# A deeper ring of gathered rows, later announcements and 8-column line edges in a two-layer graph network kernel

## The chip, the cores and the metric

The kernel runs on one core of one Trainium2 chip, as one launch. The metric is the device time of that launch in microseconds (us). A core has the engines PE (TensorE, matmuls, with its weight loads shown apart as PEld), DVE (VectorE), ACT (ScalarE), POOL (GpSimd) and SP (SyncE, which here only issues DMAs). POOL also issues the indirect DMAs that gather table rows by index; the page shows each as one DMA_INDIRECT of POOL.

## What is computed

A graph has 12,500 nodes with 256 features and 200,000 edges sorted by their destination. A graph attention layer (8 heads of 32 features) is followed by a two-step graph convolution block (256 to 128 to 64 features) with batch norms and a final dense layer. Cut to what matters here:

```
h = relu(layernorm(x)); h_ = (h @ W.T).reshape(n, 8, 32)
alpha = <h_[src], a_src> + <h_[dst], a_dst> + sum(relu(edge_attr @ edge_W.T + edge_b) * h_[dst])
alpha = leaky(alpha, 0.2)
ex = exp(alpha - segment_max(alpha, dst)[dst])
attn = ex / segment_sum(ex, dst)[dst]
x = x + segment_sum(h_[src] * attn, dst) + bias
h = relu(layernorm(x))
x = x + relu(cat(h, bn_relu(gcn(h)), bn_relu(gcn(gcn(h)))) @ Wfc + bfc)
```

## The kernel before

The phases run one after the other with a barrier between them: `units_phase` (index tables), `node_phase` (the product with W, split into bf16 parts), `gat_phase` (attention over all edges), `mid_phase`, `conv_phase` c1, `turn1_phase`, `conv_phase` c2 and `turn2_phase`.

Edges are taken in 782 **pairs** of 256. A **unit** is a pair seen by one destination tile of 128 nodes; a pair that crosses a tile's edge is two units, which makes 879 of them. `gat_phase` takes 8 units (`UL`) in a **slot**, so there are 110 slots (`UITERS`), and is a software pipeline over them: in the time of slot t, PE, DVE and ACT work out the scores of slot t, the running maxima and exponentials of slot t-1, and the weighted sums of slot t-2.

Within a slot the 16 columns of scores are handled in 8 quanta (`quantum`, `dot`); on PE, quanta 4 and 5 of a slot stand behind `lines`, quanta 6 and 7 behind `carries`. The edge attributes of a slot come as two halves, `att[0]` for quanta 0 to 3 and `att[1]` for quanta 4 to 7.

POOL gathers the source rows. A **block** is 2 pairs (`PB`), so 4 indirect DMAs (`PC`) of 128 rows with 272 floats each; there are 391 blocks, and 1564 gathers. They go into the ring `G` of `NB` = 10 blocks, which is 20 pairs. `fill` is one block: it waits until the slot in the ring is free (`wg_done`: DVE has made the last weighted product `wg` out of what lies there), issues the gathers, and ahead of the last one calls `announce` for the block before, which waits until that block's four gathers have landed and then counts `rows_ready` up. Every 8 blocks POOL loads registers from `free_row` (`load_frees`).

ACT's `source` waits on `rows_ready` and copies the 16 source scores of a unit into `ssrc`; the last of a slot's eight is needed by PE's `close`. DVE's `weigh` uses the rows two slots later and so frees them. A pair thus stays in the ring from its gather, over `source`, to `weigh` some two slots later.

SP issues the other loads in one fixed order per slot (`load`): `nodes` (rows of `h_parts`), `local_ids`, `sum_lists`, `attrs(x, 0)`, more `nodes`, then `score_lists`, which waits for `diff_done` (DVE's `tops` of the slot before, since it overwrites `flags`), the last `nodes`, and `attrs(x, 1)`. The indices of the gathers come in groups of `IG` = 16 blocks (`group`), 5 of which are held.

`lines` on PE turns the first and last maxima of each chunk into rows, with `head_of` as weights: a 128 by 128 float32 tile of which only the first 8 columns are not zero.

`conv_phase` (twice) uses the same `NB` for its own ring of gathered rows: 1564 gathers each, announced and released by SP.

Of the kernel before, what the change touches and what calls it, by code (L numbers as in the profile page):

```python
# [27 lines left out]
P = 128  # L28
NODES, FEAT, EDGES = 12500, 256, 200000
HEADS, HDIM = 8, 32  # L30
F1, F2 = 128, 64
TILES = -(-NODES // P)
# [14 lines left out]
PAIRS = -(-EDGES // PAIR)  # L47
UQ = -(-(PAIRS + TILES - 1) // P)
UL = 8
CH = 2 * UL  # L50
UITERS = -(-(PAIRS + TILES - 1) // UL)
UNITS = UQ * P
# [2 lines left out]
UREST = EDGES - UFULL * UEPP  # L55
PB = 2
PC = 2 * PB
NB = 10
BLOCKS = -(-PAIRS // PB)
USED = 2 * UL  # L60
IG = 16
IR = 5
READY = NB + IG * (IR - 1)
LINE = 1 + CH
NX, NH, NT, NO, NP = 4, 2, 4, 4, 4
# [41 lines left out]
def gnn(nc, A, out):  # L107
# [8 lines left out]
    def end_phase():  # L116

        nc.clear_and_free_semaphores(in_phase)
        nc.all_engine_barrier()
        in_phase.clear()  # L120
# [27 lines left out]
    def sb(ctx, name, shape, dt=F32):  # L148
        return ctx.enter_context(nc.sbuf_tensor(name, shape, dt))
# [4 lines left out]
    with top:  # L154
        iota_row = sb(top, "iota_row", [P, P])
        part_id = sb(top, "part_id", [P, 1])
        ident = sb(top, "ident", [P, P])
        const = (iota_row, part_id, ident)

        units_phase(nc, sb, ps, sem, held, A, const, pair_rows, attr_pairs, enc_parts, lists)  # L160
        end_phase()
        node_phase(nc, sb, ps, sem, pair, held, A, const, gat_table, h_parts)
        end_phase()
        with ExitStack() as ctx:
            dinv = sb(ctx, "dinv", [P, TILES])
            x1_norm = [sb(ctx, f"x1_{n}", [P, TILES]) for n in ("scale", "shift")]
            y1_norm = sb(ctx, "y1_norm", [P, 2])
            acc1 = sb(ctx, "acc1", [P, TILES, F1])
            acc = sb(ctx, "acc", [P, TILES, WROW])
            flat1, flat = (t[:, :, :].rearrange("p t c -> p (t c)") for t in (acc1, acc))  # L170
            acc2 = flat1[:, 0:TILES * F2].rearrange("p (t c) -> p t c", c=F2)
            y2 = flat1[:, TILES * F2:].rearrange("p (t c) -> p t c", c=P)
            z = flat[:, 0:TILES * FEAT].rearrange("p (t c) -> p t c", c=FEAT)
            y1 = flat[:, TILES * (FEAT - F1):TILES * FEAT].rearrange("p (t c) -> p t c", c=F1)
            gat_phase(nc, sb, ps, sem, pair, held, A, const, acc, flat1, gat_table, h_parts, enc_parts, lists)
            end_phase()
            mid_phase(nc, sb, ps, sem, pair, held, A, const, acc, acc1, dinv, x1_norm, x1_rows, conv1_table)
            end_phase()
            conv_phase(nc, sb, ps, sem, pair, held, const, lists, "c1", F1, acc1, conv1_table, flat)
            end_phase()  # L180
            turn1_phase(nc, sb, ps, sem, held, A, const, acc1, y1, y1_norm, acc2, dinv, conv2_table)
            end_phase()
            with ExitStack() as ctx2:
                fc = FirstColumns(nc, sb, ps, sem, pair, held, A, const, ctx2, y1, y1_norm, x1_norm, x1_rows, z)
                conv_phase(nc, sb, ps, sem, pair, held, const, lists, "c2", F2, acc2, conv2_table, flat1[:, TILES * F2:], fc)
            end_phase()
            turn2_phase(nc, sb, ps, sem, held, A, const, acc2, y2, z, dinv, x1_rows, out)
            end_phase()
# [577 lines left out]
def gat_phase(nc, sb, ps, sem, pair, held, A, const, acc, work, gat_table, h_parts, enc_parts, lists):  # L766
# [16 lines left out]
    with ExitStack() as ctx:  # L783
        def from_work(n):
            here = from_work.at
            from_work.at += n
            return work[:, here:here + n]

        from_work.at = 0
        G = from_work(NS * PROWS)  # L790
        enc = [from_work(W2) for _ in range(2)]
        both = from_work(2 * P)
        over, alpha = both[:, 0:P], both[:, P:2 * P]
        free_f = enc[0][0:1, 0:BLOCKS]
        dstr = enc[1][0:1, 0:UITERS]
        assert from_work.at <= TILES * F1
# [1 line left out]
        prod = [sb(ctx, f"ga_prod{r}", [P, W2])[:, :] for r in range(QD)]  # L798
        scans = sb(ctx, "ga_scans", [P, 2 * P + 2])
        f, g = scans[:, 1:P + 1], scans[:, P + 2:2 * P + 2]  # L800
        t1 = sb(ctx, "ga_t1", [P, P])
        t2 = sb(ctx, "ga_t2", [P, P])
        ex = sb(ctx, "ga_ex", [P, P])
        wg = [sb(ctx, f"ga_wg{r}", [P, 2, WROW]) for r in range(2)]
        hr = sb(ctx, "ga_h", [P, UL, PARTS, FEAT], BF16)
# [10 lines left out]
        stab = [sb(ctx, f"ga_stab{u}", [1, UL], I32) for u in range(2)]  # L816
        line = [sb(ctx, f"ga_line{u}", [P, 2 * LINE]) for u in range(2)]
        ends = sb(ctx, "ga_ends", [P, LINE + CH])
        picked = sb(ctx, "ga_picked", [P, 2, CH])
        carry = sb(ctx, "ga_carry", [P, 2])  # L820
        head_of = sb(ctx, "ga_head_of", [P, P])
        of_head = sb(ctx, "ga_of_head", [P, P])
        chunk_of = sb(ctx, "ga_chunk_of", [P, CH])
        idx = sb(ctx, "ga_idx", [P, IR * IG * PC], I32)
# [3 lines left out]
        mask = sb(ctx, "ga_mask", [P, 2 * LANES])  # L828
        ssrc = sb(ctx, "ga_ssrc", [P, P])
        grow = sb(ctx, "ga_grow", [P, P], BF16)  # L830
        grow_f = sb(ctx, "ga_grow_f", [CH, P])
        ones = sb(ctx, "ga_ones", [1, P])
        here = sb(ctx, "ga_here", [P, UITERS])
        z = sb(ctx, "ga_z", [HEADS, 1])
        ef = sb(ctx, "ga_ef", [P, P])
# [5 lines left out]
        raw_p = ps(ctx, "ga_raw", [P, 512])  # L841
        soft_p = ps(ctx, "ga_soft", [P, 512])
        raw, back = raw_p[:, 0:P], soft_p[:, 256:256 + P]
        line_p = soft_p[:, 0:LINE + CH]
        carry_p = soft_p[:, 64:64 + 2 * CH]
        fac_p = soft_p[:, 128:128 + HEADS]
        turn_p = soft_p[:, 160:160 + CH + HEADS]
# [59 lines left out]
        with nc.Block() as block:  # L907
            @block.sync
            def _(sp):
                def group(g):  # L910

                    if not isinstance(g, int) or g:
                        sp.wait_ge(idx_in, 16 * g)
                        take_waits(sp, held)
                    sp.dma_start(idx[:, bass.ds(g % IR * (IG * PC), IG * PC)], src_cols[:, bass.ds(g * (IG * PC), IG * PC)]).then_inc(idx_in, 16)

# [79 lines left out]
                group(0)  # L996
                sp.wait_ge(s_ones, 4)
                load(Slot(0, 0), True)
                group(1)
                for a in range(1, 4):  # L1000
                    load(Slot(0, a), True)
                many = (UITERS - 4) // UNROLL
                with sp.Fori(0, many) as i:
                    for k in range(UNROLL):
                        load(Slot(i, 4 + k), True)
                        if k % 4 == 1:
                            g = 2 * i + k // 4
                            sp.wait_ge(rows_ready, IG * g + NB + 2 * IG)
                            take_waits(sp, held)
                            group(g + 2)  # L1010
                for a in range(4 + UNROLL * many, UITERS):
                    load(Slot(0, a), a < UITERS - 1)
                    if a % 4 == 1 and a // 4 + 1 < UNITS // PB // IG:
                        sp.wait_ge(rows_ready, IG * (a // 4 - 1) + NB + 2 * IG)
                        group(a // 4 + 1)
                for m in range(UITERS - 2, UITERS):
                    sum_lists(Slot(0, m))

# [1 line left out]
            def _(pool):  # L1020
                def announce(v, r):

                    pool.wait_ge(rows_in[v], 16 * PC * (r + 1))
                    pool.sem_inc(rows_ready, 1)

                def fill(k, r, free, pairs, first=False):

                    v, n = k % NB, k // NB
                    if k % IG == 0:
                        pool.wait_ge(idx_in, 16 * (IR * r + k // IG + 1))  # L1030
                    pool.wait_ge(wg_done, free)
                    take_waits(pool, held)
                    for j in range(2 * pairs):
                        if j == 2 * pairs - 1 and not first:
                            announce((k - 1) % NB, r * (ROUND // NB) + (k - 1) // NB)
                        c = k % ROUND * PC + j
                        pool.indirect_dma_start(G[:, (v * PC + j) * HROW:(v * PC + j + 1) * HROW], None, gat_table,  # L1037
                                                bass.IndirectOffsetOnAxis(idx[:, c:c + 1], 0)).then_inc(rows_in[v], 16)
# [12 lines left out]
                pool.sem_inc(rows_ready, READY)  # L1051
                pool.wait_ge(s_free, 1)
                fill(0, 0, USED, PB, True)
                rounds = (BLOCKS - 1) // ROUND
                with pool.Fori(0, rounds) as i:
                    for k in range(1, ROUND + 1):
                        if k % FREES == 1:
                            regs = load_frees(nc, free_row[0:1, bass.ds(ROUND * i + k, FREES)])
                        fill(k, i, regs[(k - 1) % FREES], PB)
                for k in range(1, BLOCKS - ROUND * rounds):  # L1060
                    b = ROUND * rounds + k
                    if k % FREES == 1:
                        regs = load_frees(nc, free_row[0:1, b:min(b + FREES, BLOCKS)])
                    fill(k, rounds, regs[(k - 1) % FREES], min(PB, PAIRS - b * PB))
                b = BLOCKS - 1
                pool.wait_ge(rows_in[b % NB], 16 * PC * (b // NB) + 32 * (PAIRS - b * PB))
                pool.sem_inc(rows_ready, 1 + (UL * UITERS - TILES) // PB - (PAIRS - 1) // PB)
# [2 lines left out]
            def _(act):  # L1070
# [93 lines left out]
                act.sem_inc(ef_done, 1)  # L1164
                act.sem_inc(exp_done, 1)
                act.sem_inc(wt_done, 1)
                act.wait_ge(s_padded, 4)
                act.wait_ge(s_perm, 4)
                nc.scalar.copy(grow[0:CH, :], grow_f[:, :]).then_inc(s_setup, 1)
                relu(0, 0)  # L1170
# [3 lines left out]
            @block.vector  # L1174
            def _(dve):
                link = Link(dve, s_dve)
                for t in (of_head, grow, ef, head_of):
                    nc.vector.memset(t[:, :], 0.0).then_inc(s_padded, 1)
                for u in range(2):
                    nc.vector.memset(pen[u][:, :], 0.0).then_inc(s_ones, 1)  # L1180
# [27 lines left out]
                link(nc.vector.tensor_scalar(here[:, :], here_p, part_id[:, 0:1], None, ALU.is_equal))  # L1208
                link(nc.vector.tensor_scalar(gone[:, :], here[:, :], -1.0, None, ALU.mult))
                dve.wait_ge(s_turned, 1)  # L1210
                dve.wait_ge(s_padded, 4)
                nc.vector.tensor_copy(head_of[:, 0:HEADS], turn_p[:, CH:CH + HEADS])
                link(nc.vector.tensor_copy(chunk_of[:, :], turn_p[:, 0:CH]))
                link(nc.vector.tensor_scalar(ends[:, 0:1], chunk_of[:, 0:1], -BIG, None, ALU.mult))

# [962 lines left out]
```

## Time and profile before

| | us |
|---|---|
| median of 3 runs | 6793.72 |
| lowest and highest | 6788.56, 6800.89 |
| profiled execution, whole time | 6807.54 |
| its span | 6805.7 |
| of it, attention phase (about 300 to 2550) | 2250 |
| two convolution phases (about 2700 to 4680, 4760 to 6715) | 1980 and 1955 |

The page gives for each group of instructions its busy time, the mean duration of one, and the idle time of its engine just ahead of it with what ended that idle time. "issue" is time in which the engine waited for nothing that the profile shows. An engine's queue is written with a q (POOLq, SPq): a wait "<-POOLq L1024" was ended by a counter that POOL's sequencer raised at line 1024, which is in `announce`.

### The profile page before, as it was taken

Reading aid. Unit: us, or ns where it says so; the run is one execution under the profiler, and the core shown is the slowest. Engines: PE = TensorE matmul, PEld = TensorE weight load, DVE = VectorE, ACT = ScalarE, POOL = GpSimd, SP = SyncE. Lnnn points to the kernel's source line nnn. Section 1 sums busy time; section 2 is a strip of 40 time slices with the busy share of each in tenths; the row PEclk is TensorE's granted clock in tenths of the full one; section 3 lists DMA queues with packets and bytes.
Section 4 is the critical chain, followed back from the end, with each engine's and each line's share of the span. In section 5 each row is a group of like instructions: output and inputs, shape, how many; then the busy total and the mean of one; then the engine's idle time right before and its main releaser. Section 6 shows DMA issues by size and latency. Waiting matters only on the chain. (4 is left out here: it accounts for less than half of the span.)

```text
span 6805.7 us, 113516 instructions
## 1 busy us (share of the span) xinstructions
PE 4648.8 (68%) x27409; PEld 3588.3 (53%) x27409; DVE 3624.0 (53%) x11001; ACT 2112.9 (31%) x6088; POOL 4826.0 (71%) x4797
## 2 busy tenths in 40 slices
PE   2699999999999985555555555556666666666655
PEld 2467677667777764444444444445454444455443
DVE  5688888888888887333333333334333333333324
ACT  3577777777777776000000000002000000000001
POOL 2777677777777755777777777773777777777775
PEclk7899999999999998555555555555555555555556
DMA  5777777777777756222222222222111111111115
GB/s 183 247 218 217 217 215 217 213 217 218 216 220 222 215 162 206 53 53 53 53 53 53 53 53 53 53 53 60 34 35 34 34 35 34 35 34 34 33 27 164
DMA packets 518284, 778.47 MB, mean 114 GB/s; under 512 B 144324, under 2 KB 394972, under 8 KB 517481
## 3 DMA queue, kind: packets, MB, share of 16 engines
q0 software_dynamic: 176288, 376.45, 21.5%
q1 hardware_dynamic: 303586, 359.85, 16.6%
q10 hardware_dynamic: 37783, 34.96, 1.6%
q8 instruction: 253, 4.15, 0.2%
q14 instruction: 374, 3.06, 0.1%
HBM read 693.70 MB, written 81.14 MB: 114 GB/s over the span
## 5 line engine op out<-in xcount | busy, mean ns | idle before, releaser
L1736 POOL DMA_INDIRECT c_g<-conv_table,c_idx x3128 | 2969.2, 949 | 1074.7 <-issue 953.0
L1815 PE MATMUL c_sums<-c_g,acc 128*128 x7040 | 1965.2, 439 | 1689.1 <-SPq L1699 1592.3
L1815 PEld LDWEIGHTS c_sums<-c_g,acc 128*128 128x128 f32 x7040 | 1621.2, 321 | 2185.8 <-issue 2175.0
L1037 POOL DMA_INDIRECT acc<-gat_table,ga_idx x1564 | 1598.2, 1022 | 612.7 <-issue 450.3
L1779 DVE TENSOR_TENSOR acc<-acc,c_sums 128x128 f32 (+1 forms) x1760 | 447.7, 254 | 2657.6 <-PE c_sums L1815 2435.8
L1427 PE MATMUL ga_sums<-ga_wg,ga_S 128*128 128x265 f32 x3520 | 917.4, 404 | 23.8 <-DVE ga_wg L1296 18.8
L1764 DVE TENSOR_SCALAR acc<-iota_row,c_dcol 128x128 f32<-128x128 f32 x3520 | 805.6, 322 | 1.5 <-issue 0.7
L1427 PEld LDWEIGHTS ga_sums<-ga_wg,ga_S 128*128 128x128 f32 x3520 | 642.7, 192 | 189.8 <-DVE ga_wg L1296 55.0
L1377 PE MATMUL ga_dstp<-ga_oht,ga_h 128*128 128x256 bf16 x5280 | 729.1, 275 | 8.5 <-DVE ga_prod L1229 8.3
L1229 DVE SCALAR_TENSOR_TENSOR ga_prod<-acc,ga_a_dst,ga_dstp 128x512 f32<-128x512 f32 x880 | 621.4, 735 | 114.1 <-ACT acc L1075 104.3
L1920 ACT COPY acc<-t_tp 128x512 f32<-128x512 f32 (+1 forms) x25 | 14.4, 576 | 1992.8 <-PE t_tp L1938 1992.8
L1109 ACT ACTIVATE ga_S<-iota_row,ga_dcol 128x128 f32<-128x128 f32 x1760 | 607.5, 395 | 62.3 <-issue 62.0
L1377 PEld LDWEIGHTS ga_dstp<-ga_oht,ga_h 128*128 128x128 bf16 x5280 | 518.9, 99 | 176.1 <-issue 17.8
L1075 ACT ACTIVATE acc<-ga_encp 128x512 f32<-128x512 f32 x880 | 511.7, 582 | 237.0 <-PE ga_encp L1370 220.0
L1296 DVE TENSOR_TENSOR ga_wg<-acc,ga_wt 128x528 f32<-128x528 f32 x880 | 582.4, 704 | 0.5
L1112 ACT ACTIVATE ga_S<-ga_S,iota_row 128x256 f32<-128x256 f32 x880 | 447.3, 508 | 28.6
L1306 DVE TENSOR_TENSOR acc<-acc,ga_sums 128x265 f32 x880 | 376.3, 428 | 137.7 <-DVE acc L1306 66.0
L1601 ACT ACTIVATE fc_ys<-acc,y_norm 128x128 f32 (+1 forms) x98 | 48.2, 492 | 1267.7 <-PE fc_op L1622 1267.7
L1370 PE MATMUL ga_encp<-ga_att,ga_ew 128*128 128x512 bf16 x880 | 338.2, 384 | 70.8 <-DMA ga_att<-attr_rows 70.1
L1389 PE MATMUL ga_raw<-ga_prod,ga_mask 128*32 128x128 f32 x7040 | 285.0, 280 | 3.0 <-DVE acc L1233 3.0
L1622 PE MATMUL fc_op<-fc_w,fc_turned 128*128 128x256 f32 x392 | 228.8, 688 | 0.0
L1389 PEld LDWEIGHTS ga_raw<-ga_prod,ga_mask 128*32 128x32 f32 x7040 | 166.2, 109 | 96.7 <-issue 96.2
(252 smaller groups left out, 3698.4 us busy)
## 6 DMA issues: line engine op xcount, KB each, us to landing
ga_h<-h_parts SPq DMA_DIRECT2D x880, 192.0 KB
ga_dl<-dl_rows SPq DMA_DIRECT2D x110, 512.0 KB
c_g<-conv_table,c_idx POOLq DMA_INDIRECT x3128, 2.5
acc<-gat_table,ga_idx POOLq DMA_INDIRECT x1564
h_parts<-h_split SPq DMA_DIRECT2D x14, 1344.0 KB, 5.2
gat_table<-h_out SPq DMA_DIRECT2D x14, 952.0 KB, 6.5
x_rows<-md_x SPq DMA_DIRECT2D x14, 896.0 KB, 7.0
fc_x<-x_rows ACTq DMA_DIRECT2D x98, 128.0 KB, 2.0
```

The costliest lines, as they stand in the source:

```text
L1037: pool.indirect_dma_start(G[:, (v * PC + j) * HROW:(v * PC + j + 1) * HROW], None, gat_table, bass.IndirectOffsetOnAxis(idx[:, c:c + 1], 0 ...
L1075: nc.scalar.activation(enc[r], enc_p[r][:, :], ACT.Relu).then_inc(relu_done, 1)
L1109: last = nc.scalar.activation(S[b % 4][:, j, :], iota_row[:, :], ACT.Abs, scale=-1.0, bias=dcol[u][:, 2 * b + j:2 * b + j + 1])
L1229: nc.vector.scalar_tensor_tensor(prod[k % QD], enc[r], a_dst[:, r:r + 1], dst_p[r][:, :], ALU.add, ALU.mult).then_inc(prod_done, 1)
L1296: nc.vector.tensor_tensor(wg[b % 2][:, :, 0:S0].rearrange("p j (h d) -> p j h d", d=HCOLS), rows, spread(wt[u][:, lane_of(2 * b):P], [[LAN ...
L1377: last = nc.tensor.matmul(dst_p[r][:, b * PAIR:(b + 1) * PAIR], hr[:, 2 * d + b, k, c * P:(c + 1) * P], oht[d][:, b * PAIR:(b + 1) * PAIR] ...
L1389: last = nc.tensor.matmul(raw[j * LANES:(j + 1) * LANES, :], mask[:, at:at + LANES], prod[q % QD][:, j * P:(j + 1) * P], start=q == 0, sto ...
L1427: last = nc.tensor.matmul(sums[b % 2][:, 0:WROW], S[b % 4][:, j, :], wg[b % 2][:, j, :], start=j == 0, stop=j == 1)
L1736: pool.indirect_dma_start(G[:, c % (2 * SLOTS), :], None, table, bass.IndirectOffsetOnAxis(idx[:, c:c + 1], 0)).then_inc(rows_in[c // 2 % ...
L1764: last = nc.vector.tensor_scalar(S[:, u * CH + c, :], iota_row[:, :], dcol[u][:, c:c + 1], None, ALU.is_equal)
L1779: nc.vector.tensor_tensor(t, t, sums[:, b % R, 0:width], ALU.add).then_inc(add_done, 1)
L1815: last = nc.tensor.matmul(sums[:, b % R, 0:width], S[:, u * CH + 2 * b + j, :], flat[:, bass.ds(slots[b] * (2 * width) + j * width, width) ...
```

## The change

The ring has 11 blocks, so 22 pairs, in both kinds of phase. To make room, some tiles of the attention phase move between the shared work area and memory of their own, and three small tiles (`dinv`, `x1_norm`, `y1_norm`) are allocated after that phase. `fill(k)` first announces block k-2, then waits for its own slot, and then issues all four gathers without a break; two blocks are filled ahead of the loop. Index groups hold 8 blocks in place of 16, and 11 groups are held in place of 5, with four groups loaded at the start. `head_of` has 8 columns, and `lines` writes 8 partitions.

```
-NB = 10
+NB = 11
-IG = 16
-IR = 5
+IG = 8
+IR = 11
...
-        enc = [from_work(W2) for _ in range(2)]
+        enc = [sb(ctx, f"ga_enc{r}", [P, W2])[:, :] for r in range(2)]
         both = from_work(2 * P)
         over, alpha = both[:, 0:P], both[:, P:2 * P]
+        t1, t2 = from_work(P), from_work(P)
+        picked = from_work(2 * CH).rearrange("p (k c) -> p k c", k=2)
...
-        head_of = sb(ctx, "ga_head_of", [P, P])
+        head_of = sb(ctx, "ga_head_of", [P, HEADS])
...
-        grow_f = sb(ctx, "ga_grow_f", [CH, P])
-        ones = sb(ctx, "ga_ones", [1, P])
+        grow_f, ones = prod[0][0:CH, 0:P], prod[1][0:1, 0:P]
...
-        line_p = soft_p[:, 0:LINE + CH]
+        line_p = soft_p[0:HEADS, 0:LINE + CH]
...
                 load(Slot(0, 0), True)
-                group(1)
+                for g in range(1, 4):
+                    group(g)
...
-                        if k % 4 == 1:
-                            g = 2 * i + k // 4
-                            sp.wait_ge(rows_ready, IG * g + NB + 2 * IG)
+                        if k % 2 == 1:
+                            g = 4 * i + k // 2
+                            sp.wait_ge(rows_ready, IG * g + NB + 4 * IG)
                             take_waits(sp, held)
-                            group(g + 2)
+                            group(g + 4)
...
                 def fill(k, r, free, pairs, first=False):
 
-                    v, n = k % NB, k // NB
+                    v = k % NB
+                    if not first:
+                        announce((k - 2) % NB, r * (ROUND // NB) + (k - 2) // NB)
                     if k % IG == 0:
                         pool.wait_ge(idx_in, 16 * (IR * r + k // IG + 1))
                     pool.wait_ge(wg_done, free)
                     take_waits(pool, held)
                     for j in range(2 * pairs):
-                        if j == 2 * pairs - 1 and not first:
-                            announce((k - 1) % NB, r * (ROUND // NB) + (k - 1) // NB)
                         c = k % ROUND * PC + j
...
                 fill(0, 0, USED, PB, True)
+                fill(1, 0, USED, PB, True)
...
+                announce((BLOCKS - 2) % NB, (BLOCKS - 2) // NB)
...
-                for t in (of_head, grow, ef, head_of):
+                for t in (of_head, grow, ef):
...
-                nc.vector.tensor_copy(head_of[:, 0:HEADS], turn_p[:, CH:CH + HEADS])
+                nc.vector.tensor_copy(head_of[:, :], turn_p[:, CH:CH + HEADS])
```

On POOL, inside the loop over the blocks of the attention phase, this stands in a row in the kernel before. `gat_table` is the table of source rows, `acc` and `ga_idx` the ring's memory and the indices; semaphore numbers are used again in each phase, so the waits named after `un_` tiles of an earlier phase are those on the landing counters `rows_in` of the ring's blocks.

```order
L1037 DMA acc<-gat_table,ga_idx 128x272 [waits ga_wg_done]
L1037 DMA acc<-gat_table,ga_idx 128x272 x2
L1037 DMA acc<-gat_table,ga_idx 128x272 [waits un_ew_parts]
L1651 ISA
L1651 TENSOR_LOAD ga_free
L1037 DMA acc<-gat_table,ga_idx 128x272 [waits ga_wg_done]
L1037 DMA acc<-gat_table,ga_idx 128x272 x2
L1037 DMA acc<-gat_table,ga_idx 128x272 [waits un_ew_rest]
```

And this stands there in the changed kernel, at the same register load.

```order
L1036 DMA acc<-gat_table,ga_idx 128x272 [waits un_ew_parts,ga_wg_done]
L1036 DMA acc<-gat_table,ga_idx 128x272 x3
L1651 ISA
L1651 TENSOR_LOAD ga_free
L1036 DMA acc<-gat_table,ga_idx 128x272 [waits un_ew_rest,ga_wg_done]
L1036 DMA acc<-gat_table,ga_idx 128x272 x3
```

The wait on a landing has moved from ahead of a block's fourth gather to ahead of its first, beside the wait on the free slot, and it is for the block two back.

On PE, inside one slot of the attention phase, between the dots of quanta 2 and 3 of the slot's start and quantum 4 (`ga_encp`); L1404 is `lines`.

```order
 L1389 MATMUL ga_raw<-ga_prod,ga_mask 32x128 x8
 L1427 MATMUL ga_sums<-ga_wg,ga_S 128x265 x4
-L1404 MATMUL ga_soft<-ga_ends,ga_head_of 128x33
+L1404 MATMUL ga_soft<-ga_ends,ga_head_of 8x33
 L1370 MATMUL ga_encp<-ga_att,ga_ew 128x512
 L1377 MATMUL ga_dstp<-ga_oht,ga_h 128x256 x6
```

Nothing moved there; the same matmul has 8 output rows instead of 128.

## Rows read from the trace of the kernel before

**Rows 1.** Busy time by stretch: width, then PE, PEld, DVE, ACT, POOL; clock; DMA.
```profile
300.00:2550.00 2250.00, 2049.16 (x17824) 1552.54 (x17824) 1958.67 (x4438) 1694.70 (x5064) 1598.19 (x1564) 0.98 0.71 213
2700.00:4680.00 1980.00, 1037.07 (x3557) 811.12 (x3558) 648.50 (x2770) 5.28 (x9) 1484.86 (x1564) 0.51 0.20 53
4760.00:6715.00 1955.00, 1229.92 (x4296) 957.36 (x4296) 623.80 (x2940) 104.81 (x192) 1478.65 (x1558) 0.51 0.16 33
```

**Rows 2.** Groups of POOL: busy, mean ns, then idle before by releaser.
```profile
L1736 POOL DMA_INDIRECT c_g<-conv_table,c_idx x3128 | 2969.2, 949 | 1074.7 <-issue 953.0 <-DMA c_idx<-src_cols 121.7
L1037 POOL DMA_INDIRECT acc<-gat_table,ga_idx x1564 | 1598.2, 1022 | 612.7 <-issue 450.3 <-DMA acc<-gat_table,ga_idx 100.2 <-DVE ga_wg L1296 57.7
```

**Rows 3.** The instructions of `tops`: count, duration, first and last start.
```profile
L1282 DVE TENSOR_TENSOR ga_t<-acc,ga_t x110: 272/284/293, 354.1 to 2529.6; 128x128 f32<-128x128 f32 x110
```

**Rows 4.** Waits, whole span: in total, times, longest.
```profile
ACT ga_ssrc L1092 <- POOLq L1024: 116.7, 81, 4.8
PE ga_raw L1398 <- ACT ga_ssrc L1092: 80.3, 50, 4.8
PE ga_encp L1370 <- DMA ga_att<-attr_rows: 70.1, 68, 6.5
```

**Rows 5.** Timeline of one slot: start, duration, engine, line, idle before.
```profile
2444.57 0.39 PE L1370 MATMUL ga_encp<-ga_att,ga_ew 128*128 128x512 bf16 x1 [0.96 <-DMA ga_att<-attr_rows]
...
2452.21 0.29 DVE L1282 TENSOR_TENSOR ga_t<-acc,ga_t 128x128 f32<-128x128 f32 x1
...
2452.73 3.47 SPq L955 DMA_DIRECT2D ga_flags<-flag_rows  x4
...
2459.52 0.78 SPq L924 DMA_DIRECT2D ga_att<-attr_rows  x1
...
2463.68 0.39 PE L1370 MATMUL ga_encp<-ga_att,ga_ew 128*128 128x512 bf16 x1 [0.82 <-DMA ga_att<-attr_rows]
```

**Rows 6.** Two quantum-4 products, one slot apart, PE alone.
```profile
1123.31 0.39 PE L1370 MATMUL ga_encp<-ga_att,ga_ew 128*128 128x512 bf16 x1 [0.71 <-DMA ga_att<-attr_rows]
...
1141.44 0.38 PE L1370 MATMUL ga_encp<-ga_att,ga_ew 128*128 128x512 bf16 x1
```

**Rows 7.** Two quantum-4 products, four slots apart, PE alone.
```profile
2028.39 0.39 PE L1370 MATMUL ga_encp<-ga_att,ga_ew 128*128 128x512 bf16 x1 [1.27 <-DMA ga_att<-attr_rows]
...
2105.26 0.39 PE L1370 MATMUL ga_encp<-ga_att,ga_ew 128*128 128x512 bf16 x1 [0.78 <-DMA ga_att<-attr_rows]
```

**Rows 8.** Waits in those four slots, 2028 to 2105.
```profile
PE ga_encp L1370 <- DMA ga_att<-attr_rows: 4.2, 4, 1.3
...
ACT ga_ssrc L1092 <- POOLq L1024: 0.8, 1, 0.8
```

**Rows 9.** Timeline of POOL: five gathers in a row.
```profile
1514.20 1.02 POOL L1037 DMA_INDIRECT acc<-gat_table,ga_idx  x1 [0.31 <-issue]
1515.53 0.95 POOL L1037 DMA_INDIRECT acc<-gat_table,ga_idx  x1 [0.30 <-issue]
1516.79 0.95 POOL L1037 DMA_INDIRECT acc<-gat_table,ga_idx  x1 [0.30 <-issue]
1518.05 0.95 POOL L1037 DMA_INDIRECT acc<-gat_table,ga_idx  x1 [0.31 <-issue]
1519.89 0.95 POOL L1037 DMA_INDIRECT acc<-gat_table,ga_idx  x1 [0.89 <-DMA acc<-gat_table,ga_idx]
```

**Rows 10.** Waits of SP's queue, 480 to 2480.
```profile
SPq L93 <- DVE ga_t L1282: 256.6, 97, 5.4
```

**Rows 11.** Index loads: count, duration, first and last start.
```profile
L915 SPq DMA_DIRECT2D ga_idx<-src_cols x28: 288/351/501, 301.4 to 2422.6; - x28
```

**Rows 12.** Weight loads of 128 and of 32 columns in float32.
```profile
L1404 PEld LDWEIGHTS ga_soft<-ga_ends,ga_head_of x220: 187/188/338, 342.0 to 2522.8; 128*128 128x128 f32 x110
...
L1389 PEld LDWEIGHTS ga_raw<-ga_prod,ga_mask x7040: 105/110/178, 316.4 to 2513.8; 128*32 128x32 f32 x196
```

More of the change, by code:

```diff
@@ L164, in gnn @@
         with ExitStack() as ctx:
-            dinv = sb(ctx, "dinv", [P, TILES])
-            x1_norm = [sb(ctx, f"x1_{n}", [P, TILES]) for n in ("scale", "shift")]
-            y1_norm = sb(ctx, "y1_norm", [P, 2])
             acc1 = sb(ctx, "acc1", [P, TILES, F1])
@@ L176, in gnn @@
             end_phase()
+            dinv = sb(ctx, "dinv", [P, TILES])
+            x1_norm = [sb(ctx, f"x1_{n}", [P, TILES]) for n in ("scale", "shift")]
+            y1_norm = sb(ctx, "y1_norm", [P, 2])
             mid_phase(nc, sb, ps, sem, pair, held, A, const, acc, acc1, dinv, x1_norm, x1_rows, conv1_table)
@@ L800, in gat_phase @@
         f, g = scans[:, 1:P + 1], scans[:, P + 2:2 * P + 2]
-        t1 = sb(ctx, "ga_t1", [P, P])
-        t2 = sb(ctx, "ga_t2", [P, P])
         ex = sb(ctx, "ga_ex", [P, P])
@@ L818, in gat_phase @@
         ends = sb(ctx, "ga_ends", [P, LINE + CH])
-        picked = sb(ctx, "ga_picked", [P, 2, CH])
         carry = sb(ctx, "ga_carry", [P, 2])
-        head_of = sb(ctx, "ga_head_of", [P, P])
+        head_of = sb(ctx, "ga_head_of", [P, HEADS])
         of_head = sb(ctx, "ga_of_head", [P, P])
@@ L1005, in _ @@
                         load(Slot(i, 4 + k), True)
-                        if k % 4 == 1:
-                            g = 2 * i + k // 4
-                            sp.wait_ge(rows_ready, IG * g + NB + 2 * IG)
+                        if k % 2 == 1:
+                            g = 4 * i + k // 2
+                            sp.wait_ge(rows_ready, IG * g + NB + 4 * IG)
                             take_waits(sp, held)
-                            group(g + 2)
+                            group(g + 4)
                 for a in range(4 + UNROLL * many, UITERS):
                     load(Slot(0, a), a < UITERS - 1)
-                    if a % 4 == 1 and a // 4 + 1 < UNITS // PB // IG:
-                        sp.wait_ge(rows_ready, IG * (a // 4 - 1) + NB + 2 * IG)
-                        group(a // 4 + 1)
+                    if a % 2 == 1 and a // 2 + 2 < UNITS // PB // IG:
+                        sp.wait_ge(rows_ready, IG * (a // 2 - 2) + NB + 4 * IG)
+                        group(a // 2 + 2)
                 for m in range(UITERS - 2, UITERS):
@@ L1053, in _ @@
                 fill(0, 0, USED, PB, True)
-                rounds = (BLOCKS - 1) // ROUND
+                fill(1, 0, USED, PB, True)
+                rounds = (BLOCKS - 2) // ROUND
                 with pool.Fori(0, rounds) as i:
-                    for k in range(1, ROUND + 1):
-                        if k % FREES == 1:
+                    for k in range(2, ROUND + 2):
+                        if k % FREES == 2:
                             regs = load_frees(nc, free_row[0:1, bass.ds(ROUND * i + k, FREES)])
-                        fill(k, i, regs[(k - 1) % FREES], PB)
-                for k in range(1, BLOCKS - ROUND * rounds):
+                        fill(k, i, regs[(k - 2) % FREES], PB)
+                for k in range(2, BLOCKS - ROUND * rounds):
                     b = ROUND * rounds + k
-                    if k % FREES == 1:
+                    if k % FREES == 2:
                         regs = load_frees(nc, free_row[0:1, b:min(b + FREES, BLOCKS)])
-                    fill(k, rounds, regs[(k - 1) % FREES], min(PB, PAIRS - b * PB))
+                    fill(k, rounds, regs[(k - 2) % FREES], min(PB, PAIRS - b * PB))
+                announce((BLOCKS - 2) % NB, (BLOCKS - 2) // NB)
                 b = BLOCKS - 1
@@ L1166, in _ @@
                 act.sem_inc(wt_done, 1)
-                act.wait_ge(s_padded, 4)
+                act.wait_ge(s_padded, 3)
                 act.wait_ge(s_perm, 4)
@@ L1210, in _ @@
                 dve.wait_ge(s_turned, 1)
-                dve.wait_ge(s_padded, 4)
-                nc.vector.tensor_copy(head_of[:, 0:HEADS], turn_p[:, CH:CH + HEADS])
+                nc.vector.tensor_copy(head_of[:, :], turn_p[:, CH:CH + HEADS])
                 link(nc.vector.tensor_copy(chunk_of[:, :], turn_p[:, 0:CH]))
```

## The prediction

> **What bounds the kernel now.** I read the stretches first. The attention phase takes about 2250 us and the two convolutions 1980 and 1955 [rows 1]; the change touches all three through the ring, the attention phase through everything else.
>
> In the convolutions the groups of POOL show the bound: 3128 gathers of 949 ns with 953.0 us of "issue" between them, which is 0.305 us each, so one gather every 1.25 us, and 1564 of them make 1961 us, the whole of such a phase. The only other idle time is 121.7 us ahead of the two first gathers, for the index table [rows 2]. POOL never waited for a free slot in that ring.
>
> The attention phase is the opposite: several engines are nearly full, PE 2049 of 2250 us, DVE 1959, and POOL, whose 1564 gathers take 1598.2 us and 450.3 us of issue, 2048.5 us together [rows 1, 2]. So I look for the loops that repeat once per slot. The same instruction of `tops` starts at 354.1 and, 109 slots later, at 2529.6 [rows 3]: 19.96 us per slot. Three loops compete for it.
>
> First, PE's own work. Where neither the rows nor the attributes are late, quantum 4 comes again after 1141.44 - 1123.31 = 18.13 us [rows 6]. Against 19.96 that leaves 1.8 us of stalls per slot, 200 us in all. PE's two largest waits with a foreign cause are 80.3 us for `ssrc`, behind ACT's 116.7 us for POOL's announcements, and 70.1 us for `att` [rows 4].
>
> Second, POOL: 2048.5 us without any wait is 18.6 us per slot. It also waited 100.2 us in 119 places for a landing (`announce`) and only 57.7 us in 49 places for a free slot [rows 2]. With these it is at 20.1 us per slot, so POOL is as full as the phase is long, and its waits are what ACT and then PE wait for.
>
> Third, a loop through SP, which the change does not touch. In one slot quantum 4 starts at 2444.57, `tops` ends 7.93 us later (2452.50), SP, which was waiting for it, then issues `flags` and five more kinds of load and has issued `att[1]` at 2460.30, 7.80 us later, and quantum 4 of the next slot starts 3.38 us after that, having waited for the landing [rows 5]. The loop closes in 19.1 us with no help from the ring. SP was held by `tops` in 97 slots of 100, so the loop is live nearly always [rows 10].
>
> **The change part by part.** I sum against the profiled execution (span 6805.7, 6807.5 in whole), which is 13.8 us above the median of the runs; the difference in the attention phase is then taken off the median.
>
> *Later announcements.* Before, the sequencer meets the wait for block k-1 after three gathers of block k. In the timeline block k-1's last gather ends at 1515.22, three follow, and the fourth starts 0.59 us late, at 1519.89, since the landing was counted only some 4 us after that end [rows 9]. Now four gathers are issued, and then the wait is met; it can stop POOL only when a landing takes more than about 5 us instead of 4. Of the 119 waits (0.84 us each) one more gather of 1.25 us covers most: I take 85 of the 100.2 us as gone, between 0 and 100. The cost is that a block which landed early is announced up to one gather, 1.25 us, later. Behind the waiting POOL sequencer stand its own next gathers; behind the announcement stands ACT's `source`, and behind that PE's `close`.
>
> The Trainium skill, "DMA: Bandwidth & Descriptors", section "Anatomy of one DMA — SWDGE (gpsimd) path", gives such a transfer about 2.0 us plus bytes over 436,000 per us. For 128 rows of 1088 bytes that is an estimate of 2.3 us by this page, which three gathers cover, so by it the old wait would never stop POOL and the term would be 0, not 85. The row above speaks against it for this stage, where the DMA engines are busy 0.71 of the time.
>
> *Ring of 11 blocks.* The wait for a free slot, 57.7 us in the attention phase [rows 2], is met one block, about 5 us, earlier in need; the waits in question are about 1.2 us each, so nearly all go. In return block k's announcement stands behind the free slot of block k+1, as before, and this slot is now one block older. In the convolutions POOL waited for no slot, so 0 there; SP announces one block more per round of its loop, hidden behind POOL's 1.25 us per gather.
>
> *What POOL's 143 us are worth.* Not 143: the third loop takes over. A stretch where this can be read lies between 2028.39 and 2105.26 [rows 7]: ACT waited only 0.8 us for rows there, and `att` cost 4.2 us in four slots [rows 8]. It runs at 19.22 us per slot. POOL's 18.6 us leave it 3% of reserve against that, and its gathers vary, so some source waits stay. Of their 80.3 us, 0.73 us per slot, I leave a quarter, 0.2 us. That makes 19.4 us per slot, and (19.96 - 19.4) x 109 = 61 us saved.
>
> *8 columns for `lines`.* Two weight loads of 188 ns per slot become shorter; those with 32 columns take 110 ns [rows 12]. That is at least 0.16 us per slot, 17 us in all, on PE alone, and `lines` stands right ahead of quantum 4, which in most slots waits for `att` anyway [rows 4, 5]. I take 0; if that cover is gone it is a gain of 17 us or a little more. By the Trainium skill, "TensorE: Matmul & The Clock Gate", section "LDWEIGHTS (loading the stationary operand)", the time goes with the number of columns, which would put both loads near nothing and make the term up to 41 us by that estimate; hidden it is 0 as well. The granted clock was already 0.98 in this stretch [rows 1], so it has nothing to give.
>
> *Index groups of 8 blocks.* 28 index loads of 351 ns of SP each [rows 11] become 56, so 10 us of SP more. They stand behind `attrs(x, 1)` and ahead of the next slot's loads, where SP has 256.6 us of slack ahead of `score_lists` [rows 10]: 0. At the start three groups in place of one stand ahead of the second slot's loads, each behind the landing of the one before, some 2.5 us each: up to 5 us later. DVE is busy there clearing the accumulators, so I take 0, and 5 as the upper end. Moving tiles and one clearing less: 0.
>
> The sum is -61 us: a profiled span of 6745, and 6793.7 - 61 = 6733 us for the median.
>
> **The rivals.**
>
> *More than that.* If landings get shorter as POOL's bursts even out, the slot falls to the 19.1 us of the loop in rows 5, with no source wait left: 0.85 x 109 = 93 us, and with `lines` on the path 17 more: 6793.7 - 93 = 6701, down to 6684. For it: POOL without waits needs 18.6 us. Against it: the four slots of rows 7 still had 19.22.
>
> *The announcement change does not do what it says.* The landing wait is only met at another place, or it never cost POOL what it seems to, and only the ring's 57.7 us go. Since ACT's waits pass on to PE as 80.3 of 116.7, half of them arrive: 29 us, so 6765. For it: the first gather of a block now waits where the fourth did. Against it: the waits are short against the gather that now covers them. The fitted landing time cited above leads to this case, or to the next.
>
> *Slower.* ACT's 81 waits are for announcements, and each announcement of an early landed block moves back by one gather: 81 x 1.25 = 101 us, less 57.7 from the ring: +43, so 6837. It decides if the landings ACT waits for are shorter than 2.8 us, the start of the third gather behind a block's end (1515.22 to 1518.05 [rows 9]), from which the new place can be reached, and POOL is late by its order and not by its load. Against it: POOL was full for the whole phase, so saved time in it comes back in every block.
>
> *No change.* The third loop already sets the pace and its `att` waits grow by all that the `ssrc` waits lose. For it: 68 `att` waits against 50 `ssrc` waits. Against it: slots with little source wait were 0.7 us shorter [rows 3, 7].
>
> **How the numbers follow.** About 0.2%, 14 us, is what a measurement of this kernel can tell from no change. Forecast around 6733 (6715 to 6755): 0.50. More: 0.14. Announcement without effect, 6755 to 6780: 0.16. No change: 0.10. Slower: 0.10. Faster is then 0.80, same 0.11 and slower 0.09, a little of the last case ending within 14 us. The range must leave out no more than 2 in 10: from 6686, just above the end of the larger gain, to 6788.
>
> **What would show it.** In the profile after: `tops` from first to last start in 2115 us instead of 2175. POOL's landing waits at L1036's group under 30 us, its waits for `ga_wg` under 15, its gathers still near 1022 ns. ACT's wait for POOL's announcements at a third, PE's for `ssrc` near 22 us, and PE's wait for `att` not down but up, towards 100 us; if `att` waits fell too, the third loop was not what is late next. Convolutions unchanged at one gather per 1.25 us. The forecast is wrong if gathers grow longer, if the time from issue of `att[1]` to quantum 4 grows beyond 3.4 us, or if ACT's waits for announcements become more numerous.

## The result and the profile after

The changed kernel takes 6735.94 us (median of 6 runs, 6728.55 to 6738.52) against 6791.14 us for the kernel before in the same group of runs (6779.15 to 6800.89): a ratio of 0.9917, 95% interval 0.9904 to 0.9930, so 55 us or 0.8% faster. The forecast was 6733 us in a range of 6686 to 6788.

The profiled execution has a span of 6732.1 us. This is its attention phase, with the columns of [rows 1]; the phase is shorter, so the limits are its own.

```profile
300.00:2490.00 2190.00, 2009.67 (x17604) 1517.11 (x17824) 1956.97 (x4427) 1685.64 (x5063) 1578.32 (x1564) 0.99 0.73 219
```

The two groups of POOL, which answer to [rows 2]:

```profile
L1736 POOL DMA_INDIRECT c_g<-conv_table,c_idx x3128 | 2959.4, 946 | 1074.5 <-issue 951.2 <-DMA c_idx<-src_cols 122.4 <-SPq L1704 0.9
L1036 POOL DMA_INDIRECT acc<-gat_table,ga_idx x1564 | 1578.3, 1009 | 563.2 <-issue 455.3 <-DVE ga_wg L1296 77.0 <-DMA acc<-gat_table,ga_idx 26.1
```

In the convolutions nothing has changed: the same issue time, one gather every 1.25 us. In the attention phase POOL's wait for landings is down from 100.2 to 26.1 us, and its wait for a free slot is not down but up, from 57.7 to 77.0 us (60.4 in a second trace of the changed kernel, from its run further below), although the ring is larger.

The landing waits fell further than these totals say. Some 0.30 us lie between any two gathers, and where the landing event falls near such a gap the page counts the whole gap as a wait for it. Worked out gap by gap, 65 of the 119 waits before were longer than 0.4 us, and what went beyond 0.305 us was 63.9 us in all; after the change it is 4 of 74, and 3.5 us.

The instruction of `tops` again, as in [rows 3]; its output tile now lies in the work area, hence the name `acc`:

```profile
L1282 DVE TENSOR_TENSOR acc<-acc x110: 271/284/330, 352.1 to 2466.7; 128x128 f32<-128x128 f32 x110
```

From first to last these are 2114.6 us, 19.40 us per slot, against 2175.5 and 19.96. That is 61 us. The two profiled spans differ by 73.6 us; another 9.8 us of it is the busy time of the gathers in the convolutions (2969.2 against 2959.4 us), which the runs below show at either value whatever the kernel. The median moved by 55; single profiled executions differ from the median by such amounts (before: 13.8 us).

The waits that answer to [rows 4], in total, times and longest; first the weight loads for quantum 4 before, then after:

```profile
PEld ga_encp L1370 <- DMA ga_att<-attr_rows: 79.5, 76, 6.6
...
PEld ga_encp L1370 <- DMA ga_att<-attr_rows: 115.2, 111, 6.3
PE ga_dstp L1377 <- DMA ga_att<-attr_rows: 113.4, 102, 3.3
```

By the weight loads, whose records are complete in both traces, the wait for the attributes went from 79.5 us in 76 places to 115.2 in 111. On PE 220 records of `ga_encp` are missing in this trace, so the matmul behind it carries the wait, and its 113.4 us also hold the time of the matmul that is missing; they can't be set against the 70.1 us before. The second trace of the same kernel has all records:

```profile
PE ga_encp L1370 <- DMA ga_att<-attr_rows: 92.9, 104, 2.5
```

So on PE it is 70.1 us in 68 places before and 92.9 in 104 after. What is left of PE's wait for `ssrc`:

```profile
PE ga_raw L1398: 0.3, 1
```

That was 80.3 us in 50 places. So the waits for rows went to nothing and waits for attributes came in 35 places more. One slot of the timeline shows the loop of [rows 5] as before:

```profile
1509.45 0.10 PEld L1370 LDWEIGHTS ga_encp<-ga_att,ga_ew 128*128 128x128 bf16 x1 [0.41 <-DMA ga_att<-attr_rows]
...
1517.20 0.29 DVE L1282 TENSOR_TENSOR acc<-acc 128x128 f32<-128x128 f32 x1
...
1524.52 0.78 SPq L922 DMA_DIRECT2D ga_att<-attr_rows  x1
...
1528.37 0.10 PEld L1370 LDWEIGHTS ga_encp<-ga_att,ga_ew 128*128 128x128 bf16 x1 [0.74 <-DMA ga_att<-attr_rows]
```

Quantum 4 to the end of `tops` 8.04 us, to the end of the issue of `att[1]` 7.81, to the next quantum 4 3.07: 18.92 us here. As a mean of the same differences over the 100 slots from the ninth on, it is 8.24 + 8.01 + 3.20 = 19.45 us, and before 8.34 + 7.96 + 3.73 = 20.03.

These three always add up to the slot, whatever holds it, so the sum alone does not tell whether the loop set it. That is told by what lies in the last term. Worked out from the landing events of `att[1]` in 99 of these slots, the landing came 3.22 us after the end of its issue before and 3.15 us after the change, nearly the same; but PE began quantum 4 another 0.50 us behind the landing before, and 0.05 us behind it now. Before the change PE came late to it in some slots; now it is there in time and waits for the attributes in nearly all of them. That 0.45 us is most of the 0.58 by which the mean slot fell.

### The profile page after: what moved, and what is told of

Same layout as the page of the kernel before. It is cut to its first block and busy times, and to the rows that moved or that the text cites. A ratio compares the mean times of both kernels' runs of the same rounds, so it can differ in the third digit from the quotient of the medians.

```text
span 6732.1 us, 113418 instructions
## 1 busy us (share of the span) xinstructions
PE 4617.7 (69%) x27189; PEld 3559.7 (53%) x27409; DVE 3623.4 (54%) x11000; ACT 2103.4 (31%) x6088; POOL 4795.9 (71%) x4797
## 5 line engine op out<-in xcount | busy, mean ns | idle before, releaser
L1736 POOL DMA_INDIRECT c_g<-conv_table,c_idx x3128 | 2959.4, 946 | 1074.5 <-issue 951.2
L1036 POOL DMA_INDIRECT acc<-gat_table,ga_idx x1564 | 1578.3, 1009 | 563.2 <-issue 455.3
L1427 PE MATMUL ga_sums<-ga_wg,ga_S 128*128 128x265 f32 x3520 | 903.8, 399 | 11.0 <-DVE ga_wg L1296 10.8
L1377 PE MATMUL ga_dstp<-ga_oht,ga_h 128*128 128x256 bf16 x5280 | 730.6, 275 | 139.7 <-DMA ga_att<-attr_rows 113.4
L1229 DVE SCALAR_TENSOR_TENSOR ga_prod<-ga_enc,ga_a_dst,ga_dstp 128x512 f32<-128x512 f32 x880 | 617.7, 735 | 37.4 <-ACT ga_enc L1076 33.1
L1076 ACT ACTIVATE ga_enc<-ga_encp 128x512 f32<-128x512 f32 x880 | 512.5, 582 | 312.2 <-remote 242.7
L1370 PE MATMUL ga_encp<-ga_att,ga_ew 128*128 128x512 bf16 x660 | 252.7, 383 | 0.7 <-DMA ga_att<-attr_rows 0.7
```

What stands on the lines that cost most here:

```text
L1076: nc.scalar.activation(enc[r], enc_p[r][:, :], ACT.Relu).then_inc(relu_done, 1)
L1229: nc.vector.scalar_tensor_tensor(prod[k % QD], enc[r], a_dst[:, r:r + 1], dst_p[r][:, :], ALU.add, ALU.mult).then_inc(prod_done, 1)
L1377: last = nc.tensor.matmul(dst_p[r][:, b * PAIR:(b + 1) * PAIR], hr[:, 2 * d + b, k, c * P:(c + 1) * P], oht[d][:, b * PAIR:(b + 1) * PAIR] ...
L1427: last = nc.tensor.matmul(sums[b % 2][:, 0:WROW], S[b % 4][:, j, :], wg[b % 2][:, j, :], start=j == 0, stop=j == 1)
L1736: pool.indirect_dma_start(G[:, c % (2 * SLOTS), :], None, table, bass.IndirectOffsetOnAxis(idx[:, c:c + 1], 0)).then_inc(rows_in[c // 2 % ...
```

## The experiments

My theory: before, two loops were about equally long, POOL with its landing waits and the loop `tops`, SP, `att[1]`, quantum 4. (The 20.1 us per slot of POOL hold the waits for a free slot too, which are no work of its own; with the landing waits alone it is 2148.7 us, 19.5 per slot. The other loop, up to the landing, was 8.34 + 7.96 + 3.22 = 19.5 us.) The later announcements shorten the first, and the second then sets the slot. Rivals: the deeper ring made the gain, or POOL still sets the slot and the attribute waits are only where it shows.

### The parts of the change alone

**The later announcements on the kernel before**, with 10 blocks and all else as it was:

```
 def fill(k, r, free, pairs, first=False):
-    v, n = k % NB, k // NB
+    v = k % NB
+    if not first:
+        announce((k - 2) % NB, r * (ROUND // NB) + (k - 2) // NB)
...
-        if j == 2 * pairs - 1 and not first:
-            announce((k - 1) % NB, ...)
```

> The kernel before with the later announcements alone (ring of 10 blocks, index groups of 16, 128 columns). Theory: the gain of the change is POOL's landing waits (100.2 us before, 26.1 after) and so most of the 55 us are here: -40 to -50 us against before, ssrc waits of PE from 80 to under 15 us, landing waits under 30 us, waits for ga_wg up to 90 us or more since the ring is full more often. Rival (the ring did it): -5 to -15 us, ssrc waits still above 60 us.

Measured: 0.9903 of before (0.9887 to 0.9918), 6744.46 against 6805.1 us, -61 us, more than the 40 to 50 that I had expected. The slot is 19.41 us.

```profile
PE ga_encp L1372 <- DMA ga_att<-attr_rows: 86.0, 87, 6.1
...
ACT ga_ssrc L1094 <- POOLq L1024: 35.5, 31, 4.0
POOL acc L1037 <- DMA acc<-gat_table,ga_idx: 26.9, 74, 1.4
```

This part makes the whole gain. ACT still waits for rows 35.5 us with 10 blocks, and PE 15.6 us for `ssrc` (with 11 blocks 0 and 0.3 us), and at this pace that costs nothing that can be measured.

**All but the later announcements**: the changed kernel with the announcement ahead of the fourth gather again, so ring, index groups and columns without it.

```
-    v = k % NB
-    if not first:
-        announce((k - 2) % NB, ...)
...
+        if j == 2 * pairs - 1 and not first:
+            announce((k - 1) % NB, r * (ROUND // NB) + (k - 1) // NB)
```

> The changed kernel with the announcement back ahead of a block's fourth gather (ring of 11 blocks, index groups of 8, 8 columns stay). Theory: landing waits stay near 100 us and hold POOL, so only -5 to -20 us against before. Rival (the ring did it): -40 to -55 us, with the landing waits no matter.

Measured: 0.9989 (0.9980 to 0.9998), 6797.53 us, -8 us. The landing waits are back, and with them ACT's:

```profile
ACT ga_ssrc L1091 <- POOLq L1023: 111.1, 77, 4.0
...
POOL acc L1036 <- DMA acc<-gat_table,ga_idx: 91.5, 115, 2.8
...
POOL acc L1036 <- DVE ga_wg L1294: 57.2, 39, 5.7
```

The wait for a free slot did not fall with the larger ring, 57.2 against 57.7 us. So ring, index groups and columns without the later announcements give 8 us of the 55, and the rival falls.

**The 8 columns alone** on the kernel before:

```
-head_of = sb(ctx, "ga_head_of", [P, P])
+head_of = sb(ctx, "ga_head_of", [P, HEADS])
-line_p = soft_p[:, 0:LINE + CH]
+line_p = soft_p[0:HEADS, 0:LINE + CH]
```

> The kernel before with head_of of 8 columns alone. Theory: hidden ahead of quantum 4, which waits for att in most slots: 0 to -8 us. Rival (on the path in every slot): -17 us or more. The weight load at L1404 falls from 188 ns to 110 ns or less in both.

Measured: 1.0003 (0.9994 to 1.0012). The weight loads did get shorter, from a mean of 190 to one of 87 ns (by their busy time, in which two of them overlap, 10.6 us over 220 loads are the 48 ns that an expectation below takes):

```profile
L1403 PEld LDWEIGHTS ga_soft<-ga_ends,ga_head_of 128*8 128x8 f32 x220 | 10.6, 87 | 38.3 <-issue 37.8 <-DVE ga_ends L1254 0.6
```

and idle time of the same loader took their place, 38.3 us against 8.6 before. Hidden, as costed.

**The changed kernel once more**, since it and the later announcements alone had run in different groups:

> The changed kernel once more, to stand beside the later announcements alone (0.9903 of before, which ran in another group of runs than the changed kernel, 0.9917). Theory: ring, groups and columns are worth nothing at this pace, so the same as 0.9903 within 0.2%. Rival (they cost something, as the index groups on SP): above 0.992.

Measured: 0.9889 (0.9874 to 0.9904). With 0.9917 the first time, the whole change and the announcements alone (0.9903) can't be told apart. The same kernel in two groups of runs thus differs by 0.28%, 19 us, so a comparison across groups is good to no more than that. Whether the index groups of 8 blocks cost anything of their own was not tried apart from these.

### Is it the loop through SP?

**The second half of the attributes first, on the changed kernel.** This breaks the loop: SP no longer waits for `tops`, nor issues nine other DMAs, ahead of `att[1]`.

```
     nodes(x, 2, tiles)
+    attrs(x, 1)
     score_lists(x)
     nodes(x, 3, tiles)
-    attrs(x, 1)
```

> The changed kernel with the second half of the attributes (attrs(x, 1)) issued ahead of score_lists and of the last nodes, so that SP does not wait for tops and does not issue ten other DMAs ahead of it. Theory (the loop through tops, SP and att sets the slot after the change, 8.24 + 8.01 + 3.20 us = 19.45): PE's att waits fall from 116 us to under 20, the slot falls from 19.40 to about 18.8 us, -65 us against the changed kernel, 6670 us. Rival (POOL sets it: gathers, issue and waits of 2137 us in 110 slots are 19.4 us as well): 0 to -10 us against the changed kernel, with ssrc waits in the place of the att waits.

Measured: 6684.97 us, 0.9819 (0.9805 to 0.9832) against before, the fastest kernel of the study. The slot is 18.81 us:

```profile
L1282 DVE TENSOR_TENSOR acc<-acc x110: 272/284/302, 354.1 to 2404.0; 128x128 f32<-128x128 f32 x110
```

Against the changed kernel's 0.9889 to 0.9917 that is 0.7 to 1.0%, 48 to 67 us, where 65 were expected. In the slots 19.40 - 18.81 is 0.59 us, 64 us in 109. PE's waits for `att` are down to 9.8 us in 7 places. What is late next is spread: PE waits in small pieces for DVE's products. POOL is as full as the slot is long, though it hardly waits for a free slot any more: gathers, issue and landing waits are 2064.9 us, 18.8 per slot. Rows hardly come late all the same: PE waits 1.7 us for `ssrc`. Which of these sets the 18.81 us was not tried.

```profile
L1036 POOL DMA_INDIRECT acc<-gat_table,ga_idx x1564 | 1575.4, 1007 | 506.0 <-issue 454.5 <-DMA acc<-gat_table,ga_idx 35.0 <-DVE ga_wg L1296 12.1
...
PE ga_sums L1427 <- DVE ga_wg L1296: 30.5, 76, 1.9
```

**The same on the kernel before**, which asks how much that loop was worth while POOL was held:

> The kernel before with attrs(x, 1) issued ahead of score_lists and the last nodes, nothing else. Theory: POOL with its landing waits (20.1 us per slot) is the other loop, so little is won alone: 0 to -20 us against before, att waits of PE under 20 us, ssrc waits up from 80 to 120 us or more. Rival (the attribute loop was the only bound before): -60 us or more.

Measured: 0.9991 (0.9982 to 1.0000), 6 us. PE's attribute waits went (8.9 us in 5 places are left), and its waits for rows rose little; POOL still waited 107.5 us for landings:

```profile
ACT ga_ssrc L1092 <- POOLq L1024: 120.5, 82, 5.0
...
PE ga_raw L1398 <- ACT ga_ssrc L1092: 85.9, 50, 4.7
```

The size is as expected; the step of the expectation that put PE's waits for `ssrc` at 120 us or more was wrong, it was ACT that waited so long. The same edit is worth 6 us on the kernel before and about 55 us on the changed one; the later announcements are worth 61 us by themselves. That is what two loops of nearly the same length do: here 19.5 us each.

**One more DMA in the loop, on both kernels.** In `score_lists`, between the wait for `tops` and `attrs(x, 1)`, 16 rows of 256 bytes are copied to a place in memory that nobody reads.

```
+    sp.dma_start(gnn.extra_rows[u, :, :], AP(pen_rows.tensor, m * (CH * P), [[P, CH], [1, P]])).then_inc(list_in[u], 16)
     sp.dma_start(pen[u][0:CH, :], AP(pen_rows...
```

> The changed kernel with one more small DMA (16 rows of 256 bytes, copied to an unused place in memory) in score_lists, so between the wait for tops and attrs(x, 1) on SP: some 0.5 us of SP per slot. Theory (the loop through SP sets the slot): all of it reaches the time, 109 x 0.5 = +55 us against the changed kernel, slot 19.9 us, wait for tops to issue of att[1] 8.5 us. Rival (POOL sets it): 0 to +10 us.

> The kernel before with the same extra DMA. Theory: part of it hides under the ssrc waits: +20 to +40 us against before. Were the two loops fully in parallel it would be 0; were the attribute loop alone, +55.

Measured: 6859.01 us on the changed kernel, 1.0101 of before (1.0087 to 1.0116), and 6855.54 us on the kernel before, 1.0101 (1.0086 to 1.0117). So +1.8% on the one (1.0101 against 0.9917) and +1.0% on the other. From the end of `tops` to the issue of `att[1]` it was 8.87 us in both (mean over 100 slots) against 8.0: the DMA cost the loop 0.87 us and not the 0.5 that I had taken from the row of a like load; its own time is 569 ns, and the rest lies between the issues. The expected sizes were too small by that. Slots of 20.55 and 20.47 us, against 19.40 and 19.96, are +1.15 and +0.51 us: on the changed kernel all of the 0.87 us arrives and somewhat more, on the kernel before some 0.4 us of it hides. That is the time by which PE came behind the landing: 0.50 us before, 0.07 us with the extra DMA.

The two kernels now take the same time. With the loop through SP made the longer one, the change is worth nothing, and POOL's saved time stands as a wait for a free slot. In the kernel before with the extra DMA these waits are 104.8 us, beside 106.9 us for landings; in the changed kernel with it:

```profile
PE ga_encp L1372 <- DMA ga_att<-attr_rows: 206.0, 111, 6.0
POOL acc L1038 <- DVE ga_wg L1298: 195.5, 69, 7.9
POOL acc L1038 <- DMA acc<-gat_table,ga_idx: 29.0, 84, 1.8
```

### What ring and columns are worth when both loops are short

**The kernel before with later announcements and `attrs(x, 1)` first**: 10 blocks, 128 columns.

> The kernel before with the later announcements and attrs(x, 1) first, so without the deeper ring, the smaller index groups and the 8 columns. Theory: with the attribute loop gone the slot is 18.8 us and a ring of 10 blocks is full less often spared: between 0 and +25 us against the same with the ring of 11 (-1.81% against before), so -1.4 to -1.8% against before. Rival (the ring has no effect at any pace): equal to -1.8% within 0.2%. If the ring matters, ssrc waits and waits for ga_wg are visibly larger than with 11 blocks.

Measured: 0.9864 (0.9849 to 0.9879), slot 19.07 us, a little less than the 1.4% that I had expected at the least. Against the kernel before with `attrs(x, 1)` first, in the same group, the later announcements are worth 88 us here (6696.20 against 6784.63), where they were worth 61 with the loop through SP in place. Rows are late again in some slots, and ACT waits 44.8 us for them:

```profile
POOL acc L1037 <- DVE ga_wg L1298: 80.7, 58, 5.2
...
PE ga_raw L1400 <- ACT ga_ssrc L1094: 30.3, 29, 3.1
```

**The same with the 8 columns:**

> The kernel before with later announcements, attrs(x, 1) first and head_of of 8 columns; ring of 10 blocks. It splits the 0.45% between that without the 8 columns (0.9864 of before) and the changed kernel with attrs(x, 1) first (0.9819). Theory: with the attribute wait gone PE's own work counts, two weight loads that fall from 188 to 48 ns are up to 0.28 us per slot, but part of it is covered: 0.984 to 0.9864, and the ring is the larger part (ssrc waits stay near 45 us of ACT). Rival (the columns are all of it): 0.982.

Measured: 0.9842 (0.9828 to 0.9855), slot 18.99 us, between 0.9864 and the 0.9819 of all parts with `attrs(x, 1)` first. Ring with index groups, and columns, are worth 0.45% together at this pace. The three ran in three groups, but the slots of the traces say the same: 19.07 - 18.81 is 0.26 us, 28 us in all. The intervals of neighbours overlap, so how it divides stays open.

In the waits the ring does show here. With 10 blocks POOL waits 80.7 and 65.0 us for a free slot and PE 30.3 and 22.3 us for `ssrc`; with 11 blocks it is 12.1 and 1.7 us. The 65.0 and 22.3 us are with the 8 columns in, so these are not the cause; the index groups were not tried apart from the ring. So with the loop through SP out of the way rows come late again with 10 blocks, and a larger ring, which did nothing before, has something to give.

## Why the prediction was right, and where it was not

**What bounds the kernel.** Three loops were named, of 18.1 us (PE), 18.6 without and 20.1 with waits (POOL) and 19.1 (through SP). The experiments bear out the last two: break POOL's waits and 61 us go, break the SP loop in the changed kernel and some 55 more go, break the SP loop alone and 6 go. The lengths were off: POOL's was 19.5 us, since the 20.1 hold its waits for a free slot, and the loop through SP was 19.5 us on average already before, not 19.1. (Behind `flags` SP issues four more kinds of load, not five.)

**Later announcements.** 85 of 100.2 us of landing waits were taken as gone; by the page's totals 74 went (to 26.1). Neither number is the time won: about 36 of the 100.2 us were the usual gap between gathers, and of the 63.9 beyond it 60 went. That its cost, an announcement up to one gather later, would starve ACT did not come true: with the same ring ACT's waits for rows fell from 116.7 to 35.5 us. The slower case falls with it. So does the case in which the announcement has no effect. On the landing time the trace decides: from the semaphore events in the trace of before, worked out over 390 blocks, the count came at least 1.8 us, in the median 2.7 us and in a tenth of the blocks over 4.4 us behind the end of the last gather. The estimate of 2.3 us by the Trainium skill, "DMA: Bandwidth & Descriptors", section "Anatomy of one DMA — SWDGE (gpsimd) path", lies a little below the middle of these, and well below it if one counts from the start of the gather's record, 0.95 us earlier. It is far below the tail, and the tail is what a wait ahead of the fourth gather met.

**Ring of 11 blocks.** This step failed. I wrote that nearly all of the 57.7 us of waits for a free slot would go, and under 15 us would be left. They were 77.0 (60.4 in the second trace), and stayed at 57.2 where the ring was the larger and POOL still held by landings. While another loop sets the pace such a wait is what POOL does with time that it does not need, and a deeper ring does not remove it: with the loop through SP made longer it grew to 195.5 us, and with that loop broken it was 12.1 us with 11 blocks, against 65.0 and 80.7 with 10. As the sum did not rest on it (the slot was taken from the loop that is late next), the size came out all the same.

**The slot of 19.4 us.** Forecast 19.4, measured 19.40, 61 us in the slots as in the sum. But its two terms were both off and made up for each other, and that was luck: I had 19.22 for the loop through SP, read in four slots, and 0.2 for waits for rows that stay. Measured, waits for rows stayed at 0.3 us in all, and the loop, up to the landing, was 8.24 + 8.01 + 3.15 = 19.40 on average. Four quiet slots are too few to read a mean with landings that vary.

**8 columns** by themselves cost nothing and gave nothing, as costed; the loads fell further than the 110 ns of the row that I took, to 87.

**Index groups.** 56 loads of 351 ns, as worked out. At the start the three groups hold SP for 6.6 us, as feared, and that stayed covered by DVE's clearing: from POOL's first gather to the first `tops` it is 50.0 us, 49.9 before. What the groups cost by themselves was not tried.

```profile
312.10 6.60 SPq L913 DMA_DIRECT2D ga_idx<-src_cols  x3
```

**The chances.** Of the rivals, "no change" came closest in its mechanism: the attribute waits did grow, by 36 us on the weight loads and 23 us on PE. They took over that much of the 80 us that the waits for rows lost on PE, and the rest was won.

## What to carry to other kernels

When several engines are nearly full, write the phase as loops per turn, each with its length, and cost an edit as the distance to the next longest loop, not as the wait that it removes: here POOL lost 74 us of one wait and the kernel won 55. An in-order queue that only issues DMAs can hold such a loop; look at what stands ahead of the load that is late, since moving one line of SP's order ahead of a wait won as much again as the whole change. Without the change it won only 6 us. A ring that is "full" is no sign of a ring too small: its producer may just be early. It can become too small once the loop that held the consumer is gone, as the kernel with 10 blocks suggests here.

## What the runs showed that I had not expected

Adding 0.87 us to the loop through SP lengthened the changed kernel's slot by 1.15 us, since the parts of the loop behind it grew too (quantum 4 to `tops` from 8.24 to 8.42 us, issue of `att[1]` to quantum 4 from 3.20 to 3.33; the latter is the landing itself, 3.15 to 3.28). Why they grow was not tried. And the time from the issue of `att[1]` to its use became shorter with the change, 3.20 against 3.73 us on average; in the kernel with all but the later announcements it was still 3.75, and 3.27 with the announcements alone. It is not the landing that became quicker (3.22 us before, 3.15 after, 3.25 and 3.14 in those two): PE came 0.50 us behind it before, and comes 0.05, 0.49 and 0.13 us behind it in the other three. That small gap is where the gain can be read most directly.
